# Four row buffers and a finer alternation of gathers and scatters in the sum by source of a graph network

## The diff under test

The gathered rows get four buffers instead of two. Four chunks are gathered ahead of the loop instead of two. In the loop GpSimd takes one chunk at a time: the gather of chunk g + 4 (four issues), then the scatter of chunk g (four issues), where it had taken the gathers of two chunks and then the scatters of two. A gather reuses a buffer once the chunk in it, four earlier, has been normalised. VectorE and ScalarE index the buffers by g % 4. The number of gathers and scatters and all waits of the scatters stay.

```diff
--- before.py
+++ after.py
@@ -2012,7 +2012,8 @@
     with ExitStack() as st:
         def each(n, name, shape, dt=F32):
             return [st.enter_context(nc.sbuf_tensor(f"{S.tag}_{name}{i}", shape, dt)) for i in range(n)]
-        x, r, rT, rw, rows = (each(2, n, [P, K4, D]) for n in ("x", "r", "rT", "rw", "rows"))
+        x = each(4, "x", [P, K4, D])
+        r, rT, rw, rows = (each(2, n, [P, K4, D]) for n in ("r", "rT", "rw", "rows"))
         xn, rn, rnT, y = each(8, "xn", [P, K4, D]), each(4, "rn", [P, K4, D]), each(4, "rnT", [P, MAC]), each(4, "y", [P, K4, D])
         sbc, same = each(2, "sbc", [P, MAC]), each(2, "same", [P, K4, MAC])
         upper = st.enter_context(nc.sbuf_tensor(f"{S.tag}_upper", [P, MAC], F32))
@@ -2038,13 +2039,14 @@
 
         @block.gpsimd
         def _(pool):
-            def gathers(g, b):
-                pool.wait_ge(S("r"), g + 1)
-                pool.sem_inc(S("pool_pass"), 1)
+            def gathers(g):
+                if g > 3:
+                    pool.wait_ge(S("r"), g - 1)
+                    pool.sem_inc(S("pool_pass"), 1)
                 for k in range(K4):
-                    pool.indirect_dma_start(out=x[b][:, k, :], out_offset=None, in_=c.X2,
+                    pool.indirect_dma_start(out=x[g % 4][:, k, :], out_offset=None, in_=c.X2,
                                             in_offset=bass.IndirectOffsetOnAxis(ap=column(c.idxD, g, k), axis=0)
-                                            ).then_inc(S(f"slot{b}"), 16)
+                                            ).then_inc(S(f"slot{g % 4}"), 16)
 
             def adds(g, b):
                 pool.wait_ge(S("acc"), g + 1)
@@ -2057,8 +2059,8 @@
                                             in_=rows[b][:, k, :], in_offset=None, bounds_check=d.NP + MAC - 1,
                                             oob_is_err=True, compute_op=ALU.add).then_inc(S("put"), 16)
 
-            for g in range(min(2, EM)):
-                gathers(g, g)
+            for g in range(min(4, EM)):
+                gathers(g)
             pool.iota(spareI[:], pattern=[[0, EM], [P, K4]], base=d.NP, channel_multiplier=1).then_inc(S("spare"), 1)
             pool.memset(upper[:], 0.0).then_inc(S("upper_clear"), 1)
             pool.wait_ge(S("upper_clear"), 1)
@@ -2066,9 +2068,9 @@
             pool.affine_select(out=upper[:], in_=upper[:], compare_op=ALU.is_ge, fill=1.0, base=0,
                                pattern=[[-1, MAC]], channel_multiplier=1).then_inc(S("upper"), 1)
             for m in starts:
-                for g, b in edges(m + 2):
-                    gathers(g, b)
                 for g, b in edges(m):
+                    if g + 4 < EM:
+                        gathers(g + 4)
                     adds(g, b)
             pool.wait_ge(S("put"), EM * 64)
 
@@ -2157,8 +2159,8 @@
                     v.wait_ge(S(f"node_in{n % 8}"), 16 * (n // 8 + 1))
                 statistics(lnn, nodes(m), lambda n: xn[n % 8])
                 for g, b in edges(m):
-                    v.wait_ge(S(f"slot{b}"), (g - b) * 32 + 64)
-                statistics(ln, edges(m), lambda g: x[g % 2])
+                    v.wait_ge(S(f"slot{g % 4}"), g // 4 * 64 + 64)
+                statistics(ln, edges(m), lambda g: x[g % 4])
                 if m == 0:
                     v.wait_ge(S("upper"), 1)
                     v.wait_ge(S("spare"), 1)
@@ -2184,7 +2186,7 @@
 
             def edge_norm(g, b):
                 act.wait_ge(S("turned"), g + 1)
-                ln.apply(act, b, g, r[b], x[b], S("r"))
+                ln.apply(act, b, g, r[b], x[g % 4], S("r"))
 
             def node_norm(n, j):
                 act.wait_ge(S("node_turned"), n + 1)
```

## The program it belongs to

```python
h = jnp.maximum(_layernorm(x, axis=-1), 0.0)
# _L2_gnn_ref(h, edge_index, nbr_w, self_w, b)
nbr_features = h[dst]
nbr_sum = jax.ops.segment_sum(nbr_features, src, num_segments=50000)
nbr_msg = jnp.tanh(nbr_sum @ nbr_w + b)
x = x + (h @ self_w + nbr_msg)
```

## Where the time went without the edit

| what | value |
|---|---|
| median of three runs | 7231.63 us |
| the profiled execution: its own time, its span | 7238.02 us, 7236.3 us |
| mean granted TensorE clock | 0.859 |
| GpSimd busy over the span | 3785.1 us (52%) |
| first gather issue and last scatter issue of this stage | 4133.7 and 4898.6 us |
| 4400 to 4600 us: busy PE, DVE, ACT, POOL | 120.5, 112.3, 96.6, 132.5 us of 200 |
| 4400 to 4600 us: granted clock, DMA share | 0.79, 0.51 |

### One profiled run, no edit

How to read it: one execution, slowest core, us unless ns; L and a number is a source line. 1 busy time by engine, 2 the same in 40 slices (tenths; PEclk the granted TensorE clock), 3 DMA queues, 4 the chain that set the end, 5 groups by cost and what they waited for, 6 DMA issues and landing times. The chain is left out here.

```text
span 7236.3 us, 99463 instructions
## 1 busy us (share of the span) xinstructions
PE 4939.8 (68%) x24601; PEld 3428.8 (47%) x24601; DVE 4434.3 (61%) x12522; ACT 2925.2 (40%) x6444; POOL 3785.1 (52%) x3695
## 2 busy tenths in 40 slices
PE   0688865675757757745644465567999978888665
PEld 0466644544435435435423355555666644445333
DVE  4455545897878877956776665555666633357443
ACT  0566643262543624523530054455666623333100
POOL 3677752573562744711555666661111057756677
PEclk9988976897989979967875577778999989999888
DMA  2456444835627437335423455556666657779554
GB/s 72 138 178 117 125 142 144 252 93 154 180 71 230 130 112 214 92 105 158 137 59 104 127 121 120 115 118 214 252 254 258 250 165 215 215 269 339 162 151 136
DMA packets 803426, 1173.45 MB, mean 162 GB/s; under 512 B 119868, under 2 KB 408908, under 8 KB 803054
## 3 DMA queue, kind: packets, MB, share of 16 engines
q1 hardware_dynamic: 410604, 699.09, 29.8%
q0 software_dynamic: 142032, 236.74, 13.1%
q10 hardware_dynamic: 250516, 234.62, 9.6%
HBM read 573.33 MB, written 604.41 MB: 163 GB/s over the span
## 5 line engine op out<-in xcount | busy, mean ns | idle before, releaser
L1367 POOL DMA_INDIRECT source_rows<-hp_table,idxE x980 | 974.6, 994 | 453.6 <-issue 295.9
L2297 POOL COPY sagen_x_kept<-sagen_rx 128x512 f32<-128x512 f32 x98 | 95.3, 1010 | 833.2 <-DVE sagen_fin L2384 814.2
L2631 DVE TENSOR_TENSOR sage_gw<-sage_ring,invdeg 128x1024 f32<-128x1024 f32 (+1 forms) x147 | 153.9, 1047 | 595.9 <-DMA sage_ring<-r_x_table,sage_srcI 302.4
L2543 POOL DMA_INDIRECT sage_ring<-hidden_table,idxS x392 | 390.1, 995 | 198.4 <-issue 115.4
L2056 POOL DMA_INDIRECT sum_by_src<-bysrc_rows,accI x196 | 312.6, 1595 | 195.4 <-DMA sum_by_src<-bysrc_rows,accI 86.3
L2798 PE MATMUL sage_psO<-sage_agg,Wn 128*128 128x512 f32 x784 | 409.5, 626 | 0.0
L1551 POOL TENSOR_TENSOR msg_gw<-source_rows,alpha 128x512 f32 (+1 forms) x147 | 150.1, 1040 | 445.5 <-PE msg_psA L1804 317.7
L2779 PE MATMUL sage_psA<-ident,sage_gw 128*128 128x128 f32 x980 | 165.2, 318 | 268.9 <-DVE sage_gw L2631 268.6
L2639 DVE TENSOR_TENSOR_SCAN sage_agg<-sage_carried,sage_agg,sage_psA 128x512 f32<-128x512 uint8 x245 | 302.5, 1268 | 71.4 <-PE sage_psA L2779 67.0
L1803 PE MATMUL msg_psA<-ident,msg_gw 128*128 128x128 f32 x980 | 279.6, 318 | 95.9 <-DVE msg_hw L1559 92.3
L2705 ACT ACTIVATE sage_new<-sage_psO,bcol 128x512 f32<-128x512 f32 x147 | 101.0, 687 | 603.3 <-PE sage_psO L2798 603.3
(11 more groups left out here) (416 smaller groups left out, 15323.1 us busy)
## 6 DMA issues: line engine op xcount, KB each, us to landing
hp_table<-chain_hp SPq DMA_DIRECT2D x294, 256.0 KB, 2.6
msg_hd<-hp_table SPq DMA_DIRECT2D x294, 256.0 KB, 2.9
hp_table<-msg_rows ACTq DMA_DIRECT2D x245, 256.0 KB, 4.8
r_x_table<-sagen_rx SPq DMA_DIRECT2D x98, 512.0 KB, 2.6
hidden_table<-sagen_h0row SPq DMA_DIRECT2D x98, 512.0 KB, 6.1
hidden_table<-sagen_h1row SPq DMA_DIRECT2D x98, 512.0 KB, 4.2
hidden_table<-sage_rows ACTq DMA_DIRECT2D x98, 512.0 KB, 4.5
msg_extra<-x_of_dst_T SPq DMA_DIRECT2D x147, 256.0 KB, 4.2
```

The source lines that it names most:

```text
L1367: pool.indirect_dma_start(out=rows[:, m * K4 + k, :], out_offset=None, in_=c.HP[l], in_offset=bass.IndirectOffsetOnAxis(ap=column(c.idxE, ...
L2543: pool.indirect_dma_start(out=ring[b][:, k, :], out_offset=None, in_=table, in_offset=bass.IndirectOffsetOnAxis(ap=column(srcI if s == 0 e ...
```

## Expected

GpSimd was taken to set the pace. 45 chunks, each about 15.5 us before and 13.6 us after, give about 85 us; with some 8 us of start-up partly recovered, 78 us off 7231.6 us gives 7154 us, between 7112 and 7200 us.

## Measured

Change in run time: -1.3%.

| what | before | after |
|---|---|---|
| median of four runs each | 7233.53 us | 7133.78 us (7125.49 to 7145.24) |
| the profiled execution: its own time, its span | 7238.02, 7236.3 us | 7125.49, 7123.7 us |
| first gather issue to last scatter issue | 764.9 us | 667.2 us |
| first to last scatter issue | 729.2 us | 625.2 us |

The ratio of after to before is 0.9867, with a 95% interval of 0.9848 to 0.9887: about 100 us less by the medians. The profiled execution of after is the fastest of its four. The stage itself, from its first gather issue (4133.7 and 4124.9 us) to its last scatter issue (4898.6 and 4792.1 us), is 97.7 us shorter; the other 15 us between the two spans lie in code that the diff does not touch.

A forecast was written before the change was run, and what follows sets the result against it.

The forecast's parts named there:

- The main cause: Scatter stage: the second chunk's scatter waits for the first's landing, 118 us in 600; four gathers move into each wait.
- the 52.2 us put down to accI: Scatter stage, 4200 to 4800 us: 48.4 us put down to accI counted as landing wait, since that chunk's rows were ready.
- GpSimd sets the pace: Where the change acts: GpSimd sets the period before and after; the other engines' work takes 24 us per pair, below 27 us.
- the saving per chunk: 45 chunks with gathers: each about 15.5 us before and 13.6 us after, giving about 85 us.
- 1 us of waiting left behind the gathers: Between chunks' scatters: behind 5.0 us of gathers, 0 to 2 us of landing wait remain, on average about 1 us per chunk.
- landings of 5.2 to 7.1 us: After a chunk's last scatter issue: landing takes 5.2 us in the middle of the stage, up to 7.1 us seen.
- the price of an issue: GpSimd's issues, gap included: about 1.88 us per scatter and 1.26 us per gather; four of each are 7.5 and 5.0 us.
- The start-up: Ahead of the triangular mask: four chunks of gathers instead of two delay the first normalisation by some 8 us, partly recovered.
- The way to a slower kernel: Scatters share the gathers' queue: landings over 9 us after last issue, waits over 4 us per chunk, about 7262 us; slower 0.04.

## Afterwards

### Why the prediction was right, and which terms it sized wrong

The prediction had 78 us less and a time of 7154 us (7112 to 7200 us); measured were about 100 us less, 7133.78 us against 7233.53 us, a ratio of 0.9867 (0.9848 to 0.9887).

The main cause is the one it named. Before, GpSimd issued the scatters of two chunks one after the other, and the second stood waiting until the first had landed, since both add into one table. Over the stage that wait was 86.3 us by its name and 52.2 us more put down to VectorE's accI, 138.5 us in all. Now four gathers, 5 us of issuing, lie between the scatters of one chunk and those of the next, and the landing is over by the time they are issued; only the last four chunks, with no gathers left to issue ahead of them, still wait. Shown directly: with the wait alone taken away from the old kernel, by sending every second chunk's sums to another table (left out of what follows), it took 7139.61 us, 0.9853 of before; and taking it away from the changed kernel brought nothing beyond the intervals (0.9848 beside 0.9867), though in the one profiled execution the stage was 15.1 us shorter.

That the 52.2 us put down to accI were the same wait was right: they vanished with the landing wait in that run, where accI is made as before. A wait for several semaphores had been named by one that was not the last to hold it.

That GpSimd sets the pace, before and after, held. The stage lost 119.2 us of GpSimd's idle time, gained 21.3 us of its busy time and became 97.7 us shorter. VectorE's long wait for gathered rows, 283.8 us before and 38.8 us after, looks like the gain but is not its cause: without the landing wait the old kernel had the full gain while VectorE still waited 175.5 us.

The term that was too small is the saving per chunk. The prediction put a chunk at 15.5 us before and 13.6 us after; from the first to the last scatter issue a chunk took 15.2 us before (729.2 us for 48) and 13.0 us after (625.2 us). Its 13.6 us held 1 us of waiting left behind the gathers, from landings of 5.2 to 7.1 us after the last issue as the old kernel had them. (The 5.2 us, called a landing in the middle of the stage, was read at 4824 us, late in it; between 4200 and 4800 us the waits were 5.9 us on average.) In the changed kernel no wait is left between 4200 and 4700 us, because the landings themselves got shorter: the 23 that ScalarE waits for, one in a pair, took 1.9 to 5.0 us, 3.4 us on average.

What the prediction had not asked is why landings were so long. A large part was what ran beside them: before, the wait fell together with the burst of node loads and stores, with the DMA engines 0.90 busy at 286 GB/s during a wait of 7.08 us. With that burst issued later and nothing else changed, two buffers and the old grouping, the waits fell from 138.5 to 67.0 us and the kernel to 7179.35 us (0.9925 of before, 0.9908 to 0.9941). In the changed kernel the burst has not left the landings: they run at DMA shares of 0.70 and more. There the loads begin 1.8 us on average before the scatter's last issue ends, instead of 2.8 us; the eight landings whose loads began over 2.4 us before it took 4.0 to 5.0 us, the others 1.9 to 3.7 us but for one of 4.4 us. That this shift is the whole reason is not shown.

The moved burst also explains a run that nobody had right: four buffers and two pairs ahead in the old grouping, without the alternation, gave half of the gain, 0.9931 of before (0.9914 to 0.9947). The depth sets VectorE free of the gathers, which moves its node sums and the loads behind them out of the landing: the loads begin at 4410.82 us, after a wait that ends at 4408.05 us. The wait is then 2.8 us per pair, at a DMA share of 0.29. The alternation without the depth made the kernel slower, 7422.77 us, 1.0246 of before (1.0229 to 1.0263): the second gather of a pair then comes late, its rows go through 24 us of other engines, and GpSimd stands idle for about 12 us of each pair (12.45 us in the one read). So the two halves of the change are no sum of parts: the alternation needs the depth, and with both the landing costs nothing.

The term that the prediction did not have at all is the price of an issue. It took 1.88 us for a scatter and 1.26 us for a gather, gap included, as if they could not change; the issues became 21.3 us longer in all. Single issues took 2.5 to 3.5 us where they began near the start of VectorE's comparisons by source, which the new order brings about. With three of four comparisons left out, 13.4 of the 21.3 us came back. The two errors partly cancel, and in so far the time came out near by luck: no wait of 1 us left in 45 chunks is 45 us more gained, and the longer issues take 21 us of it.

The start-up was sized about right: the first scatter came 42.0 us after the first gather instead of 35.7 us, 6.3 us lost where some 8 us had been expected. The way to a slower kernel, landings of over 9 us because gathers and scatters share a queue, did not come about: with gathers between the scatters the landings seen took 1.9 to 5.0 us. Its time of 7262 us does not follow from its terms either: 4 us of waiting behind 12.5 us of issues are 16.5 us a chunk, 1 us more than the 15.5 us of before, which with the 8 us of start-up gives about 7285 us.

### What to carry to other kernels

Where one transfer must have landed before the next may be issued, put other issues of the same engine into the gap, and see first that what is issued next is ready by then: here the alternation lost 2.5% with two buffers and the full change gained 1.3%. Read a long landing together with the DMA share of its own window and with the start of the transfers beside it; moving the traffic that collides with it can be worth half of the wait, for one added wait elsewhere. A big idle time on an engine is no price: of VectorE's 283.8 us, 175.5 us could stay and the whole gain was there without the landing wait, while GpSimd's waits of 138.5 us, less 21.3 us of longer issues, cover the whole gain.

### What the runs showed of the hardware that was not expected

An accumulating scatter of four times 128 rows of 512 bytes landed 2.7 us after its last issue when the DMA engines were 0.29 busy, and 6.1 to 7.1 us after it when they were 0.90 to 0.98 busy with plain loads and stores. The share alone does not give the time: in the changed kernel landings took 1.9 to 5.0 us at shares of 0.70 and more, where the loads beside them began later.

GpSimd's issuing of an indirect DMA is held up by some of VectorE's instructions. In the changed kernel nine issues, eight scatters and a gather, that began between 0.12 us before and 0.91 us after the start of a run of eight comparisons (tensor_scalar, 128x512, 3.25 us together) took 2.46 to 3.48 us and ended 0.11 to 0.13 us after the run's end. The Trainium skill, in "SBUF — State Buffer", section "SBUF: two separate sides", has VectorE, for some of its instructions, and GpSimd share a pair of ports by an exclusive lock, and describes a GpSimd DMA beside a VectorE copy as blocked until VectorE's end plus about 115 ns. Those nine ends agree. Not all of it does: a scatter that began 1.1 us into such a run of comparisons, at 4405.48 us, took only 1.76 us. Five other scatters that began 0.0 to 0.9 us into a run took 1.6 to 1.9 us, and there the eight comparisons took 3.3 to 3.5 us. The measurement decides here: not every issue beside these instructions is held, and what settles which of the two engines is delayed was not tried further.
